# Mixture of experts behind graph attention: padding by plain DMAs, sixteen row buffers, and the last chunk's routing at other tiles

### What is the reference?

```python
x = x + _L0_gnn_ref(_layernorm(x, axis=-1), adj, Wq, Wk)
x = x + _L0_ffn_ref(_layernorm(x, axis=-1)[None], gate_w, gate_b, w1, w2, w3)[0]
...
logits = jnp.einsum('bsd,de->bse', x, gate_w) + gate_b
probs = jax.nn.softmax(logits, axis=-1)
top_probs, top_idx = jax.lax.top_k(probs, 2)
top_probs = top_probs / jnp.sum(top_probs, axis=-1, keepdims=True)
dispatch = jnp.sum(jax.nn.one_hot(top_idx, n_experts, dtype=x.dtype) * top_probs[..., None], axis=-2)
h1 = jnp.einsum('bsd,edh->bseh', x, w1)
h2 = jnp.einsum('bsd,edh->bseh', x, w2)
hidden = jax.nn.silu(h1) * h2
expert_out = jnp.einsum('bseh,eho->bseo', hidden, w3)
return jnp.einsum('bseo,bse->bso', expert_out, dispatch)
```

### Which lines change?

SyncE writes the padding: VectorE leaves the end of each expert's region as an integer, SyncE reads two at a time and stores 128 padding rows there, two experts at each of the tiles 17 to 24. The result buffers are 16. The steps that route the last chunk, which VectorE, TensorE, ScalarE and GpSimd do between the early tiles, stand at other tiles, and the low half of its rows is made by VectorE. ScalarE copies the transposed rows of tiles 2 to 18. In the second DRAM tensor the row of a token is at partition times 26 plus tile, so that what one partition reads of five tiles lies together.

```diff
-    BLOCK = P // (P // E)
+    YB = 16
+    BY_ACT = range(2, 19)
+    PADS_AT = 17
...
+            def store_padding(e):
+
+                _, ends = nc.values_load_multi_w_load_instructions(
+                    ends_i[0:1, e:e + 2], engines=[mybir.EngineType.SP], min_val=0, max_val=(E + 1) * REGION - P,
...
+                for end in ends:
+                    sp.dma_start(routed[bass.ds(end, P), :], pad_rows[:, :]).then_inc(pad_stored, 16)
...
-            for t in range(0, EARLY, 8):
-                load_tiles(t, 0, min(8, EARLY - t))
+            load_tiles(0, 0, 2)
+            load_tiles(2, 2, 6)
+            load_tiles(8, 0, PADS_AT - 8)
+            sp.wait_ge(ends_ready, 1)
+            for t in range(PADS_AT, EARLY):
+                if t < PADS_AT + E // 2:
+                    store_padding((t - PADS_AT) * 2)
+                load_tiles(t, t % 8, 1)
             sp.wait_ge(rows_stored, 16 * 4 * G)
-            sp.wait_ge(pad_stored, 16 * 4)
+            sp.wait_ge(spare_stored, 16)
+            sp.wait_ge(pad_stored, 16 * E)
...
-                             expert_out[a * P:b * P, :].rearrange("(t p) d -> p t d", p=P)).then_inc(ya_in[i], 16)
+                             expert_out[0:NP, :].rearrange("(p t) d -> p t d", p=P)[:, a:b, :]).then_inc(ya_in[i], 16)
...
             c = G - 1
+            last_rstd(c)
             scatter_rows(c - 1, 0)
-            last_rstd(c)
             scatter_rows(c - 1, 1)
...
             for t in range(EARLY):
-                store_rows(t, t % 8)
+                store_rows(t, t % YB)
                 if t == 1:
-                    free_rows(c)
-                if t == 3:
                     pool.wait_ge(gap_ready, c + 1)
                     nc.gpsimd.tensor_tensor(small[:, 8, :], euler[:, :], small[:, 7, :], ALU.pow).then_inc(gate_exp, 1)
-                if t == 4:
-                    low_rows(c)
-                if t == 7:
+                if t == 5:
                     scatter_rows(c, 0)
-                if t == 8:
+                if t == 6:
                     scatter_rows(c, 1)
-                if t == 10:
-                    store_padding()
-            spread(pool, store_rows, SLOTS, 8, EARLY, 0, done=EARLY)
+            spread(pool, store_rows, SLOTS, YB, EARLY, 0, done=EARLY)
...
+                    if isinstance(i, int) and i + 1 in BY_ACT:
+                        copy_rows(i + 1)
                     act.wait_ge(h_ps, i + 1)
...
+            weights_begin(G - 1)
+            weights_end(G - 1)
             for i in range(EARLY):
-                copy_rows(i, i % 8)
-
+                if i not in BY_ACT:
+                    copy_rows(i, i % 8)
                 if i == 0:
-                    weights_begin(G - 1)
-                    weights_end(G - 1)
+                    dve.wait_ge(weights_ready, G)
+                    mix_output(G - 1, nc.vector, step)
+                if i == 1:
+                    stats_begin(G - 1)
+                    stats_end(G - 1)
                     tails_begin(G - 2)
                     tails_end(G - 2)
+                gate_and_split(i, i % 8)
                 if i == 1:
                     places_begin(G - 2)
                     places_end(G - 2)
-                    dve.wait_ge(weights_ready, G)
-                    mix_output(G - 1, nc.vector, step)
...
                 if i == 4:
-                    epilogue_norm(G - 1)
-                if i == 6:
                     take_tiles()
-                if i == 8:
+                if i == 5:
                     epilogue_route(G - 1)
                     route_end(G - 1)
-                if i == 9:
                     epilogue_one_hot(G - 1)
...
+                if i == 7:
+                    dve.wait_ge(rows_stored, 64 * (G - 1))
+                    places_begin(G - 1)
+                    places_end(G - 1)
+                    region_ends()
+                if i == 8:
+                    last_rows_low()
                     tails_begin(G - 1)
                     tails_end(G - 1)
```

### Where does the old version spend its time?

The page is one execution under the profiler, slowest core; times in us unless marked ns, Lnnn a source line. Parts: engine busy times, 40 slices in busy tenths (PEclk is TensorE's granted clock), DMA queues, the critical chain, the costliest instruction groups (busy, mean ns, idle before and its releaser), DMA issues.

```text
span 460.3 us, 15080 instructions
## 1 busy us (share of the span) xinstructions
PE 406.1 (88%) x4868; PEld 347.5 (75%) x4868; DVE 371.7 (81%) x1116; ACT 316.4 (69%) x792; POOL 271.4 (59%) x346
## 2 busy tenths in 40 slices
PE   0887899999999999999999999999698789999900
PEld 0554799999999999999999999998464466666600
DVE  4999988887979897888888797979879657777715
ACT  1676768686867777786868686777475478888800
POOL 4545933365757575747465575757367776677620
PEclk9999999999999999999999999999989989999975
DMA  8500469647475665756665757010322433333049
GB/s 220 238 0 3 160 225 354 230 125 240 146 245 177 189 196 170 226 171 218 204 185 187 240 152 240 17 53 25 72 73 79 158 88 93 79 86 88 31 134 310
DMA packets 43960, 70.53 MB, mean 153 GB/s; under 512 B 5066, under 2 KB 27229, under 8 KB 43796
## 3 DMA queue, kind: packets, MB, share of 16 engines
q1 hardware_dynamic: 34740, 54.00, 39.1%
q0 software_dynamic: 5776, 14.38, 8.6%
q10 hardware_dynamic: 3408, 1.70, 1.2%
HBM read 60.29 MB, written 10.82 MB: 154 GB/s over the span
## 4 chain that ended last, share of the span: by engine, by line
PE 52%; DVE 22%; issue 12%; DMA 5%; ACT 4%; POOL 1%; SPq 1%; DVEq 1%; POOLq 0%; ACTq 0%
PE bank L645 5%; PE bank L640 5%; PE o_ps L674 5%; PE bank L642 5%; PE o_ps L675 5%; PE bank L641 5%; PE o_ps L676 5%; DVE p_lo L1047 4%; PE bank L767 3%; PE bank L780 3%; PE bank L769 2%; PE bank L768 2%; DMA qk_hi<-expert_rows 2%; DVE mask L1040 2%; ACT bank L889 2%
## 5 line engine op out<-in xcount | busy, mean ns | idle before, releaser
L888 ACT ACTIVATE p_hi<-bank 128x512 f16<-128x512 f32 x169 | 101.1, 598 | 55.4 <-PE bank L645 54.2
L1047 DVE TENSOR_TENSOR p_lo<-bank,p_hi 128x512 f16<-128x512 f32 x169 | 115.7, 686 | 27.9 <-ACT bank L889 27.0
L674 PE MATMUL o_ps<-f_aug,p_hi 128*128 128x129 f16 x676 | 123.7, 219 | 0.9 <-DVE p_lo L1047 0.9
L675 PE MATMUL o_ps<-f_aug,p_hi 128*128 128x128 f16 x676 | 123.7, 220 | 0.0
L676 PE MATMUL o_ps<-f_aug,p_lo 128*128 128x129 f16 x676 | 123.1, 218 | 0.0
L889 ACT ACTIVATE bank<-bank 128x512 f32<-128x512 f32 x169 | 100.8, 596 | 0.0
L640 PE MATMUL bank<-qk_hi 128*128 (+1 forms) x338 | 92.0, 272 | 2.7 <-DVE mask L1040 2.7
L645 PE MATMUL bank<-id,mask 128*128 128x128 f16 x676 | 93.0, 219 | 0.0
L642 PE MATMUL bank<-qk_hi,qk_lo 128*128 (+1 forms) x338 | 92.1, 273 | 0.0
L641 PE MATMUL bank<-qk_lo,qk_hi 128*128 (+1 forms) x338 | 92.1, 272 | 0.0
L549 POOL DMA_INDIRECT expert_rows<-adj_sb,y_idx x67 | 65.9, 983 | 26.7 <-issue 23.9
(11 more groups left out here) (192 smaller groups left out, 891.7 us busy)
## 6 DMA issues: line engine op xcount, KB each, us to landing
adj_sb<-in_adj_dram SPq DMA_DIRECT2D x24, 768.0 KB, 5.2
adj_sb<-in_adj_dram SPq DMA_DIRECT2D x12, 1024.0 KB
adj_sb<-in_adj_dram SPq DMA_DIRECT2D x12, 767.0 KB, 5.8
w_raw<-in_L_ffn_w_dram POOLq DMA_DIRECT2D x12, 512.0 KB, 6.0
adj_sb<-routed_rows SPq DMA_DIRECT2D x67, 65.0 KB
out_dram<-x_sb SPq DMA_DIRECT2D x5, 320.0 KB, 5.5
qk_hi<-expert_rows SPq DMA_DIRECT2D x4, 320.0 KB, 8.0
qk_lo<-expert_rows ACTq DMA_DIRECT2D x4, 320.0 KB, 8.7
```

Source lines behind the costliest of these rows:

```text
L674: nc.tensor.matmul(o_ps[:, a, 0:D + 1], p_hi[:, b, at], f[:, 0:D + 1], start=first, stop=False)
L675: nc.tensor.matmul(o_ps[:, a, 0:D], p_hi[:, b, at], f[:, LO:LO + D], start=False, stop=False)
L888: nc.scalar.activation(p_hi[:, b, :], bank[b][:, :], ACT.Exp).then_inc(p_hi_done, 1)
L1047: nc.vector.tensor_tensor(p_lo[:, b, :], bank[b][:, :], p_hi[:, b, :], ALU.subtract).then_inc(p_lo_done, 1)
```

### What were the times without the change?

| | |
|---|---|
| time, median of 3 runs | 459.68 us (458.69 to 459.74) |
| profiled execution, its span | 461.97 us, 460.3 us |
| first transposes of an expert tile in the chain | 326.58 us |
| three padding DMAs by GpSimd in the chain | 360.81 to 363.84 us |
| wait for a store to land behind them | 3.67 us from 364.63 us |
| TensorE's last product in the chain | 428.49 us |
| GpSimd's last store in the chain, landed | 442.26 us |
| TensorE busy in 390 to 400 us, GpSimd | 10.00 us, 7.01 us |

### Did it help?

Faster: a run takes 1.6% less time than it did.

The changed kernel takes 452.67 us (median of 4, 451.98 to 453.05) against 459.71 us beside it: 0.9843 of the time, 95% interval 0.9820 to 0.9866, 7.0 us faster. The profiled executions lie further apart, spans of 460.3 and 451.3 us, since that of before, 461.97 us, was 2.3 us above its median; some 1 us of the 9.0 us was there already at the end of the attention.

A forecast was written before the change was run, and what follows sets the result against it. The prediction took GpSimd's list of indirect DMAs to bound the kernel up to the last store: 4.1 + 1.9 + 0.7 - 2.5 = 4.2 us, plus 1.2 us of read-back, 5.4 us faster: 454.3 us, range 449.8 to 458.2.

The forecast's parts named there:

- its main step: In the experts' part, what comes off GpSimd's list of indirect DMAs comes off the end: stores 4.2 us earlier.
- a shorter list of GpSimd's DMAs: Up to the last store: padding DMAs 4.1 us, last chunk's low rows 1.9, power 0.7, less 2.5; 4.2 us earlier.
- the read-back of the expert rows: At the tail, 9.57 us before; pieces of 2,560 bytes in place of 512 give 12%, 1.2 us.
- sixteen buffers alone: In the experts' part, they only let TensorE run further ahead of GpSimd's same list; forecast 459.7 us, no change.
- the list: GpSimd's indirect DMAs, one after the other: 67 stores of expert rows, 8 scatters, 3 for padding; their sum sets the end.
- what comes off GpSimd's list comes off the end: From about 329 us to the last store GpSimd is hardly ever idle, so shortening its list by 4.2 us shortens the kernel.
- TensorE as done at 428.49 us: At the end, with TensorE taken as done, two stores 1.40 us apart were read as the pace of GpSimd's list.
- The feared way: Early tiles: ScalarE's 17 copies of some 0.3 us bind, earlier routing makes GpSimd wait; 461.5 us, chance of slower 0.05.
- the 2.5 us that the prediction took off for it: Before the scatters, the places of the chunk before the last come later, so the first scatter starts about 2.5 us later.

### Why the prediction came close, and which step failed

**The forecast time held, its main step did not.** The prediction said 454.3 us, 5.4 us faster: 4.2 us from a shorter list of GpSimd's DMAs and 1.2 us from the read-back of the expert rows. Measured were 452.67 us against 459.71 us, 7.0 us faster. The direction was right, the first reason wrong. That the time came out near is luck: sixteen buffers alone, forecast to give nothing, gave the largest part measured, and the list, forecast as the largest part, did not bind.

**The main cause: ScalarE stood still for want of a free result buffer.** ScalarE makes the result of each tile, and GpSimd stores it. The prediction said that sixteen buffers alone only let TensorE run further ahead of the same list. That step failed: alone, in the kernel before, they gave 3.4 us (455.99 us against 459.42 us). In the kernel before GpSimd fell 9.6 us behind at tile 11, behind the scatters and the padding, all eight result buffers were taken, and ScalarE stood still for 4.58 us. TensorE ran dry, busy for 1.75 us of 5 us, and its granted clock was 0.66 in the next 5 us, part of them at 1.2 GHz. With sixteen buffers alone it was 1.00 in the same stretch. The low clock made the stand dearer: after its end the next three results came 1.92 us apart on average and not 1.40 us. In the changed kernel the stand is gone for two reasons that each go a long way: sixteen buffers, and a GpSimd that is never more than 6.5 us behind. With eight buffers put back the changed kernel took 453.47 us, hardly more; the two short stands that are left, 1.0 and 1.3 us, did not reach the end.

**Failed: "what comes off GpSimd's list comes off the end".** GpSimd does not bind the kernel before behind tile 21. Its stores follow 1.28 us apart while it lags and 1.40 us apart from tile 22 on, each 0.83 to 0.87 us behind ScalarE's result but for the last tile's. So it waits for tiles that come every 1.40 us; a shorter list could have changed nothing there. It can act earlier, by a smaller backlog. Taking the padding off GpSimd alone, in the kernel before, left its list about 3.8 us shorter and its backlog at tile 11 at 6.6 us in place of 9.6 us, but the time was 461.22 us against 459.42 us, slower. That is no clean test of the list, as TensorE then waited 6.6 us for rows behind SyncE's padding. The slip in reading was to take TensorE as done at 428.49 us because the chain of waits leaves it there; the window of 430 to 440 us in the kernel before has TensorE busy for 7.86 of the 10 us (the first number behind the width of the window):

```profile
430.00:440.00 10.00, 7.86 (x75) 5.31 (x73) 5.37 (x15) 6.87 (x26) 7.06 (x8) 1.00 0.05 10
```

"Issue" ahead of the stores was a wait that the profile did not name. With sixteen buffers alone the list came back into play: GpSimd started a store every 1.28 us to the last and ended some 0.3 us behind the tiles' pace. In the changed kernel the last result comes 108.75 us after the copy of the first table of tiles, against 109.92 us with sixteen buffers alone. A list as long as before would hardly have followed that; no run has the change with the padding left on GpSimd, so what the shorter list is worth there is open.

**Right in kind, too small: the read-back.** Forecast were 1.2 us, from the rates of two slices of the page. With the old layout put back the changed kernel keeps 5.0 us of its 7.0 us, so the layout gives some 2.0 us (1.8 us in the traces, from the last store to the end); pieces of 2,560 bytes move at 402 to 415 GB/s, pieces of 512 bytes at about 345 GB/s. The page's slices, 11.5 us wide, mixed the read-back with the additions and the write, and hid that difference. The Trainium skill, "DMA: Bandwidth & Descriptors", "Specifications", puts the least transfer for line rate at 512 bytes; here the two sizes differ by some 18%, and the measurement decides.

**Not forecast: VectorE's steps for the padding.** They stood in the chain of waits of the kernel before, 1.4 us at tile 13 and 1.3 us at tile 14:

```profile
351.73 0.08 DVE ends_i L1233
351.84 0.19 DVE ends_i L1234
352.05 0.19 DVE ends L1235
352.26 0.39 DVE ends L1236
352.68 0.20 DVE pad_pick L1237
352.90 0.20 DVE pad_end L1238
...
354.08 0.08 DVE pad_idx L1242
354.18 0.17 DVE pad_row L1244
354.37 0.17 DVE sched L1245
354.56 0.17 DVE pad_row L1246
354.76 0.48 DVE pad_row L1247
355.26 0.16 DVE pad_idx L1248
```

With the padding alone moved to SyncE, and these steps gone, the results of tiles 10 to 12 lie 2.77 us apart in place of 4.56 us, 1.8 us less. In the changed kernel, where other steps of the routing moved too, tiles 10 to 16 take 8.88 us in place of 11.14 us. Taking 3.4 us for the stand and 2.0 us for the read-back from 7.0 us leaves 1.6 us for these steps, the earlier routing and the cost that follows. That the parts add up so is an assumption, and how the 1.6 us are shared was not taken apart.

**Not forecast: what SyncE pays.** Two padding stores and one load take it 2.7 us on average in the changed kernel, the other engines need 1.4 us for a tile, and so tiles 23 to 27 wait for their rows: tile 27 comes 14.42 us after tile 19, where eight tiles at 1.40 us take 11.2 us. Some 3 us are given back there. With the places of those tiles read in one go the turn fell to 2.3 us and the last tile came 1.4 us earlier in the trace, counted from the copy of the first table of tiles; the time, 451.77 us with a ratio of 0.9802 (0.9764 to 0.9841), is not clearly below that of the change.

**The feared way did not come.** The prediction's strongest way to a slower kernel was that ScalarE, with the copies of 17 tiles, becomes the bound of the early tiles. With the copies back on VectorE the last tile came 108.76 us after that copy of the table, with them on ScalarE 108.75 us: at the end they neither cost nor give. The first scatter did start 2.0 us later, close to the 2.5 us that the prediction took off for it, and it did not reach the end.

### What carries over to other kernels?

An engine without idle time in the profile may still be the one that waits: compare when each of its items starts with when its input was ready, and compare its stride while it lags with its stride later. A queue of buffers has to hold the worst backlog and the landing of the stores, not the mean, and the place of a burst (scatters, padding) decides the worst. Work moved to an engine that "only" issues transfers has its own turn time there, to be set against the time of a tile.

### What did the runs show of the hardware?

- A store by GpSimd's indirect DMA of 128 rows of 512 bytes has a stride of 1.28 us when its data is ready, and starts 0.83 to 0.87 us after the end of the result that it waits for. The gap ahead of it on GpSimd is 0.30 us in the first case and some 0.42 us in the second, and the profile books both as "issue".
- SyncE's queue shows about 0.43 us for each padding store of 65 KB and about 0.35 us for a load, but a turn of two stores and one load takes 2.7 us on average with the reads of addresses from a table, and 2.3 us with part of these reads moved out.
- Issuing its five read-backs took SyncE 4.85 us in pieces of 512 bytes in the kernel before (4.57 us in the changed kernel with the old layout) and 2.66 us in pieces of 2,560 bytes.
